# Two RWKV blocks on one core: the pieces of a slot in another order on three engines

## The chip, the cores and the metric

One core of a Trainium2 chip runs the whole program. The metric is the device time of one execution in microseconds (us), less is better. The core's engines are TensorE (PE: matmuls into PSUM, its weight loads are shown as PEld), VectorE (DVE), ScalarE (ACT), GpSimd (POOL) and SyncE (SP, which here only issues DMAs). Each engine runs its own program in order, and they meet by semaphores.

## The reference, cut to what matters

Two RWKV layers one after the other, on 16 sequences of 112 tokens and 512 channels (32 heads of 16). For one layer:

```
xa = layernorm(x);  sx = previous token of xa - xa
lo = tanh((xa + sx * maa_x) @ maa_w1)                     # five low-rank parts
x5[j] = xa + sx * (maa_stack[j] + lo[j] @ maa_w2[j])      # j = k, w, v, r, g
w = exp(-exp(time_decay + tanh(x5[w] @ td_w1) @ td_w2))
r, k, v = x5[r] @ Wr.T, x5[k] @ Wk.T, x5[v] @ Wv.T;  g = silu(x5[g] @ Wg.T)
per head and token t:  a = k_t v_t^T;  out_t = r_t (u * a + s);  s = a + w_t * s
x1 = x + (groupnorm(out) * g) @ Wo.T
xc = layernorm(x1); the same shift gives xk, xr
x = x1 + sigmoid(xr @ Wfr.T) * (square(relu(xk @ Wfk.T)) @ Wfv.T)
```

## The kernel before

The work is cut into 16 steps (8 pairs of sequences in layer 0, then the same in layer 1). A step needs a long chain of work over all engines, so the kernel runs as a software pipeline of slots, s = -2 to 17. In slot s the scan of step s runs, and around it the projections of step s+1, the layer norm, the shift and the low-rank mix of step s+2 (pieces a_..., lora_..., decay_..., mix_...), the output part of step s-1 (w_..., wo_..., c_...) and the feed-forward part of step s-2 (fk, fr, fv, c_key, c_gated, c_out). Each of PE, DVE and ACT has a function slot(s) which is the order of these pieces, written out by hand; do(piece, step) leaves out steps outside 0 to 15. All loops are unrolled, so this order is the engine's program. POOL and SP have loops of their own, which do not depend on slot(s).

The scan of a step is 16 units (i = 0 to 15, two value columns each). For each unit POOL copies the first state and multiplies key by value (L479, L481) into one of 8 ring buffers, DVE runs scan (L743, in place, with the decay in PSUM tile ps_d) and read (L750, times the receptance rec), and after every second unit PE sums over the rows (sum_mm, L595). POOL may multiply unit n when read of unit n-2 is done, and when sum_mm has freed the ring buffer. The decay in ps_d is one tile for both sequences of a step: ACT rewrites it (spread) before unit 0 and before unit 8, each time after the scan that used it last.

PE uses three PSUM tiles. ps_x is shared by key_mm, value_mm, receptance_mm, gate_mm, fk_mm (product, L494), fr_mm, fv_mm, wo_mm (L503), a_turn_mm, c_turn_mm (L513) and decay_mm (L553, L560). Each of these waits until ACT has copied out the result of the product ahead of it in PE's order; this list of waits (the last argument, `after(...)`) is written for both orders. ps_m belongs to lora_mm (L531) and mix_mm (L543): mix_mm n may start when DVE's mix_mul n-1 (L730) has read the tile, and mix_mul n fills one of two buffers xm, to which mix_add (L735) adds xa. The order of the five is w, k, v, r, g: decay_mm reads mix 0, key_mm 1, value_mm 2, receptance_mm 3, gate_mm 4. mix_mul n also waits until the product that read the buffer two mixes ago is done; mix_mul 0 of a step so waits for gate_mm of the step before it.

ACT does the copies out of PSUM (key_keep, value_keep, rec_keep, gate_keep with Silu, wo_keep, fv_keep, c_relu, c_receptance with Tanh), the layer norms' square roots (a_deviation, c_deviation, w_deviation) and scalings (a_normalise, c_normalise, a_affine, c_affine), the shifts' products (lora_in_scale, key_parts, receptance_parts), the two exponentials of the decay (decay_tanh, decay_exp, decay_out), and it issues the stores of value and gate (value_store, gate_store). When an activation's function is not in the loaded table, an ACT_TABLE_LOAD stands ahead of it, behind the piece's wait.

On DVE, c_residual (L803) waits for wo_keep and for a DMA: c_out (L822) writes x1 of step s-2, SP stores it, and only then loads the residual of step s-1 into the same tile. a_factors and c_factors (L689, L691) turn a layer norm's deviation into the factors that a_normalise and c_normalise need. SP's queue issues in order, for each unit three ahead, four DMAs of v_rep (L322), and between them the loads and stores of the step; the load of the gate of step s-1 (L342) waits in slot s for gate_store of step s, and what is behind it in SP's queue are the v_rep loads from unit 7 on.

## Time and profile before

| | |
|---|---|
| median of 3 runs | 1680.36 us (1678.76 to 1681.13) |
| the profiled execution's own time | 1679.17 us |
| its span, first to last instruction | 1677.3 us |
| PE busy | 1349.4 us (80%) |
| DVE busy | 1274.0 us (76%) |
| ACT busy | 633.4 us (38%) |
| POOL busy | 568.9 us (34%) |
| mean granted clock of TensorE | 0.896 |

The page's times are of one profiled execution. A row of the timeline gives the start, the length, the engine, the line and the operation, and in brackets how long the engine sat idle ahead of it and who released it. The next instruction of DVE starts about 0.08 us before the recorded end of the one ahead of it, so the cost of one is read from start to start.

### The profile page before, as it was taken

To read this page: it belongs to the slowest core of one execution; us is meant where nothing else is said; L and a number is where in the kernel's file an instruction comes from. 1 tells how busy PE (TensorE), PEld (TensorE's weight loads), DVE (VectorE), ACT (ScalarE), POOL (GpSimd) and SP (SyncE) were. 2 spreads that over 40 slices of the span, in tenths; PEclk is the share of its full clock that TensorE was granted. 3 is DMA by queue.
4 is the path that set the end of the run, shared out by engine and by line. 5 is a ranking of instruction groups with operands and counts; after the bars stand their busy time and mean duration, and the time that the engine had idled before them with its cause. 6 is when DMAs were issued, how large, how long until landed. Compare 5 with 4: busy or idle time off the path is not lost.

```text
span 1677.3 us, 20264 instructions
## 1 busy us (share of the span) xinstructions
PE 1349.4 (80%) x7360; PEld 982.7 (59%) x7360; DVE 1274.0 (76%) x1123; ACT 633.4 (38%) x1205; POOL 568.9 (34%) x516
## 2 busy tenths in 40 slices
PE   5868779789697978969798787978969797895585
PEld 5756566575565657556565656657556565753243
DVE  3297968779686887868788786877978688789831
ACT  2422343343433324443342534334343333424234
POOL 0144433334333333333334332333433334335400
PEclk9987889899898998989899898989989898996778
DMA  7453644435254444835446383444525344354410
GB/s 284 110 127 106 167 110 123 122 107 158 77 148 118 120 129 121 273 97 149 120 114 166 95 226 98 122 133 107 148 78 152 113 127 117 99 156 131 122 44 11
DMA packets 256659, 215.06 MB, mean 128 GB/s; under 512 B 107184, under 2 KB 240432, under 8 KB 254256
## 3 DMA queue, kind: packets, MB, share of 16 engines
q1 hardware_dynamic: 204336, 191.75, 41.0%
q10 hardware_dynamic: 52224, 22.02, 4.9%
q8 instruction: 58, 0.95, 0.2%
q14 instruction: 41, 0.34, 0.1%
HBM read 176.99 MB, written 36.70 MB: 127 GB/s over the span
## 4 chain that ended last, share of the span: by engine, by line
PE 39%; DVE 39%; ACT 11%; issue 8%; ACTq 2%; DMA 1%; SPq 0%; POOL 0%; DVEq 0%; POOLq 0%
PE ps_x L494 19%; DVE ring L743 14%; DVE ring L750 7%; PE ps_m L531 5%; PE ps_m L543 4%; ACT L898 3%; PE ps_x L503 3%; DVE xm L730 3%; PE ps_w L595 2%; PE ps_x L553 2%; ACTq L986 2%; PE ps_x L513 2%; ACT o_ch L898 1%; PE ps_w L615 1%; DVE o_ch L798 1%
## 5 line engine op out<-in xcount | busy, mean ns | idle before, releaser
L743 DVE TENSOR_TENSOR_SCAN ring<-ps_d,ring 128x896 f32<-128x896 f32 x256 | 515.8, 2015 | 50.8 <-ACT ps_d L898 50.8
L481 POOL TENSOR_TENSOR ring<-key,v_rep 128x888 f32<-128x888 f32 x256 | 530.5, 2072 | 21.7 <-DMA v_rep<-v_chan 21.4
L479 POOL COPY ring<-s 128x8 f32<-128x8 f32 x256 | 50.5, 197 | 1002.3 <-DVE ring L750 963.3
L750 DVE TENSOR_TENSOR ring<-ring,rec 128x896 f32<-128x896 f32 x256 | 278.8, 1089 | 0.4
L730 DVE TENSOR_TENSOR xm<-ps_m,sx 128x896 f32<-128x896 f32 x80 | 86.2, 1077 | 165.4 <-PE ps_m L543 82.7
L494 PE MATMUL ps_x<-xk,w_fk 128*128 128x224 f32 x512 | 129.6, 424 | 69.1 <-DVE xk L808 69.1
L494 PEld LDWEIGHTS ps_x<-xk,w_fk 128*128 128x128 f32 x512 | 118.4, 235 | 81.1 <-DVE xk L808 75.5
L595 PE MATMUL ps_w<-ring,con 128*32 128x224 f32 x2048 | 130.1, 374 | 36.5 <-DVE ring L750 36.0
L543 PE MATMUL ps_m<-lor,lora 128*128 128x224 f32 x640 | 153.8, 389 | 4.1 <-DVE xm L730 2.8
L543 PEld LDWEIGHTS ps_m<-lor,lora 128*128 128x128 f32 x640 | 133.1, 214 | 20.5 <-issue 11.1
L898 ACT ACT_TABLE_LOAD x85 | 109.1, 1283 | 94.6 <-issue 36.1
L513 PE MATMUL ps_x<-con,xn_c 112*128 112x112 f32 x128 | 27.7, 397 | 128.3 <-ACT gate L898 117.0
L503 PE MATMUL ps_x<-w_o,o_ch 128*112 128x512 f32 x256 | 119.2, 620 | 6.2 <-DVE o_ch L798 6.2
L531 PE MATMUL ps_m<-xm,lora 128*96 128x224 f32 x256 | 78.9, 486 | 53.4 <-DVE xm L715 53.4
L503 PE MATMUL ps_x<-w_fr,xr 128*112 128x512 f32 x256 | 113.7, 597 | 0.0
L595 PEld LDWEIGHTS ps_w<-ring,con 128*32 128x32 f32 x2048 | 55.0, 112 | 98.6 <-DVE ring L750 45.3
L503 PE MATMUL ps_x<-w_fv,kk 128*112 128x512 f32 x256 | 112.5, 592 | 0.0
L531 PEld LDWEIGHTS ps_m<-xm,lora 128*96 128x96 f32 x256 | 57.9, 232 | 80.3 <-DVE xm L715 65.3
L494 PE MATMUL ps_x<-xm,w_r 128*128 128x224 f32 x512 | 103.0, 360 | 0.0
L513 PEld LDWEIGHTS ps_x<-con,xn_c 112*128 112x128 f32 x128 | 22.5, 223 | 135.8 <-issue 123.0
L494 PE MATMUL ps_x<-xm,w_v 128*128 128x224 f32 x512 | 101.0, 356 | 0.0
L494 PE MATMUL ps_x<-xm,w_k 128*128 128x224 f32 x512 | 100.9, 355 | 0.0
(78 smaller groups left out, 1839.1 us busy)
## 6 DMA issues: line engine op xcount, KB each, us to landing
v_rep<-v_chan SPq DMA_DIRECT2D x1024, 112.0 KB, 2.7
v_chan<-v_x ACTq DMA_DIRECT2D x16, 448.0 KB, 3.6
v_head<-v_x ACTq DMA_DIRECT2D x32, 224.0 KB, 5.3
v_bh<-v_head SPq DMA_DIRECT2D x16, 448.0 KB, 3.8
g_mid<-gate ACTq DMA_DIRECT2D x16, 448.0 KB, 3.2
gate<-g_mid SPq DMA_DIRECT2D x16, 448.0 KB, 3.8
o_head<-o_bh SPq DMA_DIRECT2D x16, 448.0 KB, 2.7
o_ch<-o_head SPq DMA_DIRECT2D x16, 448.0 KB
```

The source lines that it names most:

```text
L479: nc.gpsimd.tensor_copy(tile_of(i)[:, :, :, 0], s0[p][:, :, b, jp * PAIR:(jp + 1) * PAIR]).then_inc(kv_done, 1)
L481: nc.gpsimd.tensor_tensor(tile_of(i)[:, :, :, 1:T], over_pair(key[p], b, 0, T - 1), v_rep[:, n % VRING].rearrange("p q (j t) -> p q j t", ...
L494: mm = nc.tensor.matmul(chunk(ps_x, m), w[:, c, m * P:(m + 1) * P], cols(src, c), start=(c == 0), stop=(c == CH - 1))
L503: mm = nc.tensor.matmul(ps_x[0:T, b, 0:E], seq_cols(src, c, b), w[:, c, :], start=(c == 0), stop=(c == CH - 1))
L513: mm = nc.tensor.transpose(chunk(ps_x, c)[:, b * T:(b + 1) * T], src[0:T, b * E + c * P:b * E + (c + 1) * P], ident[0:T, 0:T])
L531: mm = nc.tensor.matmul(ps_m[0:ROWS, 0, m * N:(m + 1) * N], w1[:, c, m * ROWS:(m + 1) * ROWS], cols(xx, c), start=(c == 0), stop=(c == CH ...
L543: mm = nc.tensor.matmul(chunk(ps_m, m), w2[:, j, m * P:(m + 1) * P], lor[:, (j // 3) * N:(j // 3 + 1) * N], start=True, stop=True)
L595: mm = nc.tensor.matmul(ps_w[32 * q:32 * q + 32, kk // 2, (kk % 2) * N:(kk % 2 + 1) * N], sel[:, 2 * b + th, :], two[:, :, q, :, th * TH:( ...
L730: tt(pair(xm[n % 2]), halves(ps_m), pair(sx), ALU.mult).then_inc(mix_read, 1)
L743: nc.vector.tensor_tensor_scan(state, decay, state, 0.0, ALU.mult, ALU.add).then_inc(scanned, 1)
L750: tt(tile_of(i), tile_of(i), over_pair(rec[parity(s)], i // PER_SEQ, 0, T), ALU.mult).then_inc(read_done, 1)
L898: return nc.scalar.activation(o, i, f, **kw)
```

## The change

Only the three slot(s) functions differ. No piece is changed, none is added or removed, and POOL's and SP's programs are the same. Where a piece moved from one slot to the next, its step is written with one less or one more; so some parts of the diff are a shift of the point at which a slot is cut. Besides these shifts:

- PE: sum_mm 0 stands behind value_mm, fr_mm and mix_mm 4, fv_mm behind sum_mm 0; gate_mm stands ahead of lora_mm; c_turn_mm ahead of sum_mm 5 and 6, and mix_mm 1, decay_mm and mix_mm 2 behind them.
- DVE: many pieces that stood behind a scan stand behind a read (mix_mul 2, mix_add 2, c_key_in, bonus_key, w_norm, a_factors, c_gated, c_gate, a_shift, lora_in_add); mix_mul 0 and mix_add 0 are two units later; a_statistics is earlier, a_factors one unit later.
- ACT: w_deviation stands ahead of value_keep; gate_keep stands ahead of c_deviation and lora_tanh; c_deviation ahead of lora_tanh; spread of the next step's first half ahead of decay_exp; decay_out behind receptance_parts; gate_store is in the next slot, behind c_relu; value_store behind c_receptance.

```diff
@@ TensorE: slot(s)
-                do(key_mm, s + 1)
-                do(mix_mm, s + 1, 3)
-                do(fk_mm, s - 2)
+                do(mix_mm, s + 1, 4)
                 do(sum_mm, s, 0)
-                do(value_mm, s + 1)
-                do(mix_mm, s + 1, 4)
+                do(fv_mm, s - 2)
                 do(sum_mm, s, 1)
-                do(fr_mm, s - 2)
-                do(fv_mm, s - 2)
                 do(sum_mm, s, 2)
                 do(bonus_key_mm, s)
                 do(receptance_mm, s + 1)
                 do(a_turn_mm, s + 2)
                 do(sum_mm, s, 3)
                 do(wo_mm, s - 1)
+                do(gate_mm, s + 1)
                 do(lora_mm, s + 2)
                 do(sum_mm, s, 4)
                 do(bonus_mm, s)
                 do(mix_mm, s + 2, 0)
-                do(gate_mm, s + 1)
+                do(c_turn_mm, s - 1)
                 do(sum_mm, s, 5)
-                do(c_turn_mm, s - 1)
+                do(sum_mm, s, 6)
                 do(mix_mm, s + 2, 1)
                 do(decay_mm, s + 2)
-                do(sum_mm, s, 6)
                 do(mix_mm, s + 2, 2)
                 do(sum_mm, s, 7)
+                do(key_mm, s + 2)
+                do(mix_mm, s + 2, 3)
+                do(fk_mm, s - 1)
+                do(value_mm, s + 2)
+                do(fr_mm, s - 1)
@@ VectorE: slot(s), the order after the change
+                do(read, s - 1, 14)
+                do(mix_mul, s + 1, 1)
+                do(scan, s - 1, 15)
+                do(mix_add, s + 1, 1)
+                do(read, s - 1, 15)
+                do(a_statistics, s + 2)
                 do(scan, s, 0)
                 do(mix_mul, s + 1, 2)
+                do(read, s, 0)
                 do(mix_add, s + 1, 2)
+                do(c_key_in, s - 2)
+                do(scan, s, 1)
                 do(w_mean, s - 1)
                 do(read, s, 1)
                 do(scan, s, 2)
+                do(w_centre, s - 1)
                 do(c_receptance_in, s - 2)
...
                 do(w_var, s - 1)
                 do(read, s, 3)
+                do(bonus_key, s)
+                do(mix_mul, s + 1, 3)
                 do(scan, s, 4)
+                do(mix_add, s + 1, 3)
                 do(w_reciprocal, s - 1)
                 do(read, s, 4)
+                do(w_norm, s - 1)
                 do(scan, s, 5)
                 do(read, s, 5)
+                do(mix_mul, s + 1, 4)
                 do(scan, s, 6)
                 do(mix_add, s + 1, 4)
                 do(read, s, 6)
+                do(a_factors, s + 2)
                 do(scan, s, 7)
+                do(read, s, 7)
+                do(c_gated, s - 2)
+                do(scan, s, 8)
+                do(read, s, 8)
+                do(c_gate, s - 1)
                 do(bonus_value, s)
                 do(scan, s, 9)
                 do(c_out, s - 2)
+                do(read, s, 9)
                 do(a_shift, s + 2)
                 do(scan, s, 10)
+                do(read, s, 10)
                 do(lora_in_add, s + 2)
                 do(scan, s, 11)
                 do(c_residual, s - 1)
                 do(read, s, 11)
                 do(scan, s, 12)
+                do(c_statistics, s - 1)
                 do(read, s, 12)
                 do(scan, s, 13)
                 do(c_factors, s - 1)
                 do(read, s, 13)
                 do(scan, s, 14)
+                do(mix_mul, s + 2, 0)
+                do(mix_add, s + 2, 0)
@@ ScalarE: slot(s)
-                do(key_parts, s - 2)
-                do(spread, s, 0)
-                do(decay_out, s + 1)
                 do(key_keep, s + 1)
                 do(receptance_parts, s - 2)
+                do(decay_out, s + 1)
+                do(c_relu, s - 2)
+                do(gate_store, s)
                 do(w_square, s - 1)
-                do(c_relu, s - 2)
+                do(a_deviation, s + 2)
+                do(w_deviation, s - 1)
+                do(value_keep, s + 1)
                 do(c_key, s - 2)
-                do(value_keep, s + 1)
+                do(c_receptance, s - 2)
                 do(value_store, s + 1)
-                do(w_deviation, s - 1)
-                do(a_deviation, s + 2)
-                do(c_receptance, s - 2)
                 do(a_normalise, s + 2)
                 do(fv_keep, s - 2)
                 do(spread, s, 1)
                 do(c_affine_heads, s - 1)
+                do(own_factors, s - 1)
                 do(rec_keep, s + 1)
                 do(a_affine, s + 2)
                 do(lora_in_scale, s + 2)
                 do(wo_keep, s - 1)
-                do(own_factors, s - 1)
+                do(gate_keep, s + 1)
+                do(c_deviation, s - 1)
                 do(lora_tanh, s + 2)
-                do(c_deviation, s - 1)
                 do(c_normalise, s - 1)
-                do(gate_keep, s + 1)
-                do(gate_store, s + 1)
                 do(c_affine, s - 1)
                 do(decay_tanh, s + 2)
+                do(spread, s + 1, 0)
                 do(decay_exp, s + 2)
+                do(key_parts, s - 1)
```

## Rows read from the trace of the kernel before

**Rows 1.** Stretches of the profile: busy time (x instructions) per engine, PEclk, DMA share, GB/s.
```profile
801.00:900.00 99.00, 83.15 (x462) 61.00 (x461) 79.39 (x71) 39.10 (x77) 35.57 (x32) 0.91 0.45 121
...
860.00:901.00 41.00, 40.62 (x228) 25.21 (x226) 36.55 (x31) 16.86 (x31) 16.27 (x16) 1.00 0.57 151
```
**Rows 2.** Timeline of DVE: unit 0's scan of steps 0, 1, 2, 14, 15.
```profile
82.98 2.02 DVE L743 TENSOR_TENSOR_SCAN ring<-ps_d,ring 128x896 f32<-128x896 f32 x1 [3.47 <-ACT ps_d L898]
...
158.71 2.01 DVE L743 TENSOR_TENSOR_SCAN ring<-ps_d,ring 128x896 f32<-128x896 f32 x1
...
248.52 2.02 DVE L743 TENSOR_TENSOR_SCAN ring<-ps_d,ring 128x896 f32<-128x896 f32 x1 [3.65 <-ACT ps_d L898]
...
1440.56 2.02 DVE L743 TENSOR_TENSOR_SCAN ring<-ps_d,ring 128x896 f32<-128x896 f32 x1 [3.35 <-ACT ps_d L898]
...
1524.54 2.02 DVE L743 TENSOR_TENSOR_SCAN ring<-ps_d,ring 128x896 f32<-128x896 f32 x1 [2.80 <-ACT ps_d L898]
```
**Rows 3.** Waits of DVE, 801.15 to 900.1 us: us in total, times, longest.
```profile
DVE xm L730 <- PE ps_x L494: 5.3, 1, 5.3
DVE xm L730 <- PE ps_m L543: 5.0, 1, 5.0
DVE osum L787 <- ACT osum L898: 4.4, 1, 4.4
DVE ring L743 <- ACT ps_d L898: 3.3, 1, 3.3
DVE x L803 <- DMA x<-x_in: 1.4, 1, 1.4
```
**Rows 4.** Waits of PE, 801.15 to 900.1 us.
```profile
PE ps_x L513 <- ACT gate L898: 8.4, 1, 8.4
PE ps_x L494 <- DVE xk L808: 4.0, 1, 4.0
PE ps_m L531 <- DVE xm L715: 2.7, 1, 2.7
PE ps_x L560 <- ACT v_x L898: 0.4, 1, 0.4
```
**Rows 5.** Timeline of DVE in slot 7.
```profile
800.14 1.08 DVE L750 TENSOR_TENSOR ring<-ring,rec 128x896 f32<-128x896 f32 x1
801.15 2.01 DVE L743 TENSOR_TENSOR_SCAN ring<-ps_d,ring 128x896 f32<-128x896 f32 x1
803.08 1.44 DVE L715 TENSOR_TENSOR xm<-xm,xa 128x896 f32<-128x896 f32 x1
...
846.23 1.09 DVE L735 TENSOR_TENSOR xm<-xm,xa 128x896 f32<-128x896 f32 x1
```
**Rows 6.** Timeline of POOL beside Rows 5.
```profile
801.35 0.20 POOL L479 COPY ring<-s 128x8 f32<-128x8 f32 x1 [3.22 <-DVE ring L750]
801.50 2.07 POOL L481 TENSOR_TENSOR ring<-key,v_rep 128x888 f32<-128x888 f32 x1
```
**Rows 7.** Timeline of PE in slots 7 and 8.
```profile
804.57 4.95 PE L531 MATMUL ps_m<-xm,lora 128*96 128x224 f32 x16 [2.65 <-DVE xm L715]
...
830.52 2.86 PE L543 MATMUL ps_m<-lor,lora 128*128 128x224 f32 x8
...
840.80 6.32 PE L494 MATMUL ps_x<-xm,w_k 128*128 128x224 f32 x32
...
852.67 8.00 PE L494 MATMUL ps_x<-xk,w_fk 128*128 128x224 f32 x32 [4.04 <-DVE xk L808]
```
**Rows 8.** Timeline of ACT in slot -2: table loads and the first decay.
```profile
15.32 1.28 ACT L898 ACT_TABLE_LOAD   x1
...
30.25 1.54 ACT L898 ACTIVATE wdec<-ps_x,pa 128x224 f32<-128x224 f32 x4 [1.11 <-PE ps_x L560]
```
**Rows 9.** Timeline of SP's queue behind c_out in slot 7.
```profile
800.69 0.58 SPq L350 DMA_DIRECT2D x_mid<-x  x1
...
804.35 0.32 SPq L346 DMA_DIRECT2D x<-x_in  x1
```

More of the change, by code:

```diff
@@ L824, in slot @@
             def slot(s):
+                do(read, s - 1, 14)
[4 more added lines that the diff above has]
+                do(a_statistics, s + 2)
                 do(scan, s, 0)
                 do(mix_mul, s + 1, 2)
+                do(read, s, 0)
                 do(mix_add, s + 1, 2)
+                do(c_key_in, s - 2)
+                do(scan, s, 1)
                 do(w_mean, s - 1)
-                do(read, s, 0)
@@ L831, in slot @@
-                do(scan, s, 1)
-                do(c_key_in, s - 2)
-                do(w_centre, s - 1)
                 do(read, s, 1)
                 do(scan, s, 2)
+                do(w_centre, s - 1)
                 do(c_receptance_in, s - 2)
-                do(a_statistics, s + 2)
                 do(read, s, 2)
                 do(scan, s, 3)
-                do(mix_mul, s + 1, 3)
                 do(w_var, s - 1)
                 do(read, s, 3)
+                do(bonus_key, s)
+                do(mix_mul, s + 1, 3)
@@ L843, in slot @@
                 do(scan, s, 4)
+                do(mix_add, s + 1, 3)
                 do(w_reciprocal, s - 1)
-                do(mix_add, s + 1, 3)
                 do(read, s, 4)
+                do(w_norm, s - 1)
                 do(scan, s, 5)
-                do(w_norm, s - 1)
-                do(bonus_key, s)
-                do(a_factors, s + 2)
                 do(read, s, 5)
+                do(mix_mul, s + 1, 4)
                 do(scan, s, 6)
-                do(mix_mul, s + 1, 4)
                 do(mix_add, s + 1, 4)
@@ L855, in slot @@
                 do(read, s, 6)
+                do(a_factors, s + 2)
                 do(scan, s, 7)
-                do(bonus_value, s)
-                do(read, s, 7)
-                do(scan, s, 8)
-                do(c_gate, s - 1)
-                do(c_gated, s - 2)
-                do(read, s, 8)
+                do(read, s, 7)
[3 more added lines that the diff above has]
+                do(c_gate, s - 1)
+                do(bonus_value, s)
@@ L863, in slot @@
                 do(scan, s, 9)
                 do(c_out, s - 2)
+                do(read, s, 9)
                 do(a_shift, s + 2)
-                do(read, s, 9)
                 do(scan, s, 10)
+                do(read, s, 10)
                 do(lora_in_add, s + 2)
-                do(read, s, 10)
                 do(scan, s, 11)
                 do(c_residual, s - 1)
-                do(c_statistics, s - 1)
                 do(read, s, 11)
                 do(scan, s, 12)
-                do(mix_mul, s + 2, 0)
+                do(c_statistics, s - 1)
@@ L876, in slot @@
                 do(read, s, 12)
                 do(scan, s, 13)
-                do(mix_add, s + 2, 0)
                 do(c_factors, s - 1)
@@ L881, in slot @@
                 do(scan, s, 14)
-                do(mix_mul, s + 2, 1)
-                do(read, s, 14)
-                do(scan, s, 15)
-                do(mix_add, s + 2, 1)
-                do(read, s, 15)
+                do(mix_mul, s + 2, 0)
+                do(mix_add, s + 2, 0)
             nc.vector.memset(eps[:, :], EPS).then_inc(eps_set, 1)
```

## The prediction, made before the change was run

> **What bounds the kernel now.** I read first the stretches, then DVE's timeline, the waits of DVE and PE, and the timelines of PE, ACT and SP around them. In slots 2 to 13 the pipeline is full: unit 0's scan of step 14 starts 1440.56 - 248.52 = 1192.04 us after that of step 2, 99.3 us a slot; slot 0 takes 75.7, slot 1 89.8, slot 14 84.0 [rows 2]. In such a slot PE is busy 83.2 and DVE 79.4 us of 99 [rows 1], so no engine is full: the slot is long because PE, ACT and DVE wait for each other in turn. DVE's waits are five, 19.4 us together [rows 3]; without them its own work is 99 - 19.4 = 79.6.
>
> PE's larger waits are 15.1 us [rows 4], and they cost more than their length. After them the same kind of product is slower: 8.00 us for fk against 6.32 for w_k, 4.95 for 16 products of lora where w_k's rate gives 3.2, 2.86 for 8 of a mix where it gives 1.6 [rows 7]: 1.7 + 1.8 + 1.2 = 4.7 us a slot. Where PE is busy 40.62 of 41 us its granted clock is 1.00, 2.4 GHz; over the whole slot it is 0.91, so part of it runs at 1.2 [rows 1]. PE's own work at the full level is 83.2 - 4.7 = 78.5.
>
> **The change, part by part.** Nothing is added or removed, so only waits can change. I walked one full slot of the new order with durations of the rows. Time 0 is the start of read(s-1, 14). A read is 1.0 and a scan 1.93 from start to start [rows 5]; a product of 32 matmuls is 6.2, a mix a quarter of it [rows 7]; the other pieces are 0.3 to 1.7. DVE without any wait then ends mix_add 1 at 5.3, read 15 at 6.3, c_key_in at 14.4, c_receptance_in at 22.7, w_var at 27.4, mix_mul 3 at 30.6, a_factors at 45.1, c_gate at 53.5, a_shift at 59.9, lora_in_add at 64.2, c_statistics at 71.7, and is to start c_residual at 66.2 and mix_mul 0 at 77.9; it is through at 80. Each wait of rows 3 in turn:
>
> *gate ahead of lora* (the 5.3 on w_g's product). mix_mul 0 now comes 2 units later, and gate_mm ends about 69, not behind mix_mm 0: 9 us to spare, wait gone.
>
> *gate_keep ahead of c_deviation and lora_tanh* (the 8.4 of PE and, behind it, the 5.0 of DVE on mix 1). gate_keep no longer waits for c_normalise, so c_turn_mm starts when c_normalise is done. What is late next: c_statistics 71.7, then on ACT c_deviation with its table load 73.4, lora_tanh with a load 75.2, c_normalise 76.8; PE c_turn 78.0, sum 5 and 6 79.8, mix_mm 1 81.3. DVE wants mix 1 at 81.0. Of 5.0 some 0.4 is left. lora_tanh now stands behind c_deviation; mix_mm 0 starts at 75.3 where PE is free at 74.6: a new wait of 0.7.
>
> *w_deviation ahead of value_keep* (4.4). w_var ends 27.4, w_deviation 27.8, w_reciprocal is wanted at 33.9: gone. value_keep stands behind it, so fr_mm, which needs ps_x free, starts at 28.3, not 27.2: a new 1.1 on PE.
>
> *spread ahead of decay_exp and key_parts* (3.3). Scan 15 ends at 3.9, spread 4.8, scan 0 is wanted at 7.7: gone. decay_exp follows at 6.4 and key_mm wants it at 7.2.
>
> *c_residual's DMA* (1.4). The store leaves at 800.69, the load behind it at 804.35 [rows 9], and the piece ran at 808.8 after its 1.4: 8.1 us from store to use. c_out ends at 57.9 and the store is free to leave, so the tile is there at 66.1 against 66.2: gone, with nothing to spare.
>
> *Table loads.* In slot -2 one load ahead of lora_tanh (15.32) served decay_exp too: that had none of its own at 30.25 [rows 8]. So the new order has five a slot as before (Sqrt, Tanh, Silu, Sqrt, Tanh with Exp); the one ahead of decay_exp moves ahead of lora_tanh. Cost counted above.
>
> *gate_store in the next slot, value_store later.* ACT issues gate_store at 22, behind fk's copy; SP waits for its landing until about 27. Behind it is v_rep of unit 7, wanted by POOL at 40. Nothing, under 7 us of cover at least. c_gate wants the gate at 52. The next step's v is wanted 35 us after value_store.
>
> *sum_mm 0 behind fr.* It frees buffers for unit 8 at 37; POOL wants them at 45. Nothing.
>
> *a_normalise ahead of fv_keep* is as it was, but with less room: receptance_mm needs fv_keep, which waits for a_factors (45.1) and a_normalise (46.7). It starts at 47.4 where PE is free at 47.0: 0.4.
>
> PE so has 78.5 + 1.1 + 0.7 + 0.4 + 0.4 (tanh in decay_mm, as before) + 0.3 = 81.4, with no wait long enough to be like those before the slow products.
>
> *Pieces moved from behind a scan to behind a read.* POOL's multiply starts 0.2 us after a read ends and ran 801.50 to 803.57 [rows 6]. lora_in_add, which takes both inputs from SBUF, started at 803.08 and took 1.44; mix_add at 846.23, POOL idle, took 1.09. It ended 0.95 after POOL's end: it was held until POOL was through [rows 5]. The scan (one input in PSUM) took 2.01 beside POOL all along. Eight pieces a slot are held so, some 3 us in DVE's 79.6. In the new order seven such pieces start at a read's end, ahead of POOL. No row shows that case. Lower bound: POOL waits 1 us instead, the next read meets its end and loses 0.2, and DVE drops to 79.6 - 3.0 + 1.1 = 77.7. Upper bound: POOL comes first and each is held 2.25 us. I take the lower for the seven, since DVE's next piece starts at the read's end and POOL 0.2 later. Two places are open: c_key_in straight behind mix_add 2, and the second instruction of a_factors, which starts 0.2 us after the read as POOL does: 0 to 2.25 each, so DVE is 77.7 to 82.2. The Trainium skill, page SBUF — State Buffer, section "SBUF: two separate sides", states that the pair of ports is locked for a whole instruction by whichever starts first; held pieces in the trace agree, and by it alone the seven cost nothing and the sum is the lower bound.
>
> **Sum.** The slot cannot be under PE's 81.4 nor DVE's 77.7 to 82.2. I take 82.5: PE's side and 1.1 for hand-overs and one of the two open places, as the two are close. Slots 2 to 13: 1192.0 - 12 x 82.5 = 202. Slot 0 had one long DVE wait, 9.7, for gate_mm: it becomes 66 (DVE's own work), -9.7. Slot 1 is a full one less four feed-forward pieces (some 1.4 each, as lora_in_add in rows 5): 77, -12.8. Slot 14 is one less step 16's eight pieces (some 1.1 each): 74, -10. The fill: gate_mm ahead of lora_mm and spread ahead of decay_exp bring the first scan from 83.0 to about 74.3, -8.7. The drain after 1524.54 is one chain through every engine, its order is hardly changed: 0. Together 243: 1679.17 - 243 = 1436. The profiled execution is 0.07% under the median of 1680.36, which I leave.
>
> **The rivals.**
> (a) One ring of waits is left that the walk does not show, of 5 to 8 us a slot like those of rows 3 and 4, most likely the one with the least room: a_factors held, a_normalise, fv_keep, receptance_mm late, PE slow after it. Slot 90: 1436 + 12 x 7.5 + 4 = 1530. For it: five hand-overs have under 1 us to spare. Against: each must fail by more than its neighbours' cover.
> (b) POOL wins every port lock: 9 pieces x 2.25 = 20 on DVE's 76.6, slot 97: 1679 - 12 x 2.3 - 30 (fill, slots 0, 1, 14) = 1620. Against: the 0.2 us of rows 5 and 6.
> (c) Slower: SP's queue. Its load of the gate now waits for a store behind fk's product, and v_rep of unit 7 on stand behind it; a late v_rep stops POOL, the scans, c_key_in and so the next fk. It decides from 24 us later than in the walk (7 of cover and the 16.8 gained): at 26, slot 101.5, 1679 + 12 x 2.2 = 1705. Against: the store of rows 9 let the load behind it go after 3.7 us, and that load was used 4.4 later; 24 is far from both.
> (d) The shifts cancel and the waits only change name: 1680, slot 99. Against: the five waits of rows 3 have each a named cause that is moved.
>
> **How the numbers follow.** Forecast (slot 79 to 87.5) 0.74, (a) 0.17, (b) 0.03, (c) 0.04, (d) 0.02. A microsecond of slot is 12 us of time, and 2 more in slots 1 and 14. At slot 79 (PE's waits all hidden): 1436 - 49 = 1387. At 87.5 (PE's 81.4, both open places 4.5, and a slow product of 1.7 after them): 1436 + 70 = 1506; this is the forecast's own range. The range reaches a little into (a), to slot 88: 1387 to 1513. A measurement of this kernel tells about 0.2% from no change. Faster: 0.74 + 0.17 + 0.03 = 0.94; same 0.02; slower 0.04.
>
> **What would show it.** Right: in a full slot the five DVE waits of rows 3 are gone or under 1 us; c_turn's wait for the gate is gone; PE's granted clock is near 1.00; unit 0's scans are 80 to 85 us apart; the first at 74; pieces behind a read take 1.0 to 1.1 and POOL's first copy starts a microsecond later. Wrong: a DVE wait above 3 us in every full slot, c_key_in or a_factors held for 2 us, receptance_mm idle behind fv_keep, or scans waiting for v_rep.

## The result and the profile after

The changed kernel takes 1378.49 us (median of 4 runs, 1376.1 to 1379.08) against 1680.49 of the kernel before, a ratio of 0.8202 with a 95% interval of 0.8187 to 0.8216. The forecast was 1436 and its range began at 1387, so the change won 302 us where 244 were forecast, and the time lies 8.5 us below the range.

Unit 0's scans of steps 0, 1, 2, 14 and 15 and the last scan, on DVE's timeline of the changed kernel:

```profile
74.42 2.00 DVE L743 TENSOR_TENSOR_SCAN ring<-ps_d,ring 128x896 f32<-128x896 f32 x1
...
141.26 2.00 DVE L743 TENSOR_TENSOR_SCAN ring<-ps_d,ring 128x896 f32<-128x896 f32 x1
...
214.24 2.00 DVE L743 TENSOR_TENSOR_SCAN ring<-ps_d,ring 128x896 f32<-128x896 f32 x1
...
1160.98 2.02 DVE L743 TENSOR_TENSOR_SCAN ring<-ps_d,ring 128x896 f32<-128x896 f32 x1
...
1235.31 2.01 DVE L743 TENSOR_TENSOR_SCAN ring<-ps_d,ring 128x896 f32<-128x896 f32 x1
...
1298.93 2.01 DVE L743 TENSOR_TENSOR_SCAN ring<-ps_d,ring 128x896 f32<-128x896 f32 x1
```

With [rows 2] and the two spans (1677.3 and 1376.8) this splits the 300.5 us of the profiled executions by stage:

| stage | before | after | won | forecast |
|---|---|---|---|---|
| fill, to the first scan | 83.0 | 74.4 | 8.6 | 8.7 |
| slot 0 | 75.7 | 66.8 | 8.9 | 9.7 |
| slot 1 | 89.8 | 73.0 | 16.8 | 12.8 |
| slots 2 to 13 | 1192.0 | 946.7 | 245.3 | 202 |
| slot 14 | 84.0 | 74.3 | 9.7 | 10 |
| from the scan of step 15 on | 152.8 | 141.5 | 11.3 | 0 |

A full slot is 78.0 us, not 82.5; nine of the twelve are between 77.4 and 78.6, slot 6 is 88.7, slot 9 80.2 and slot 13 76.1. Against the forecast 43 us more were won in slots 2 to 13, 11 from the scan of step 15 on and 4 in slot 1. The stretch of slot 3 (columns as in [rows 1]), and then all waits of DVE and PE in it:

```profile
292.30:370.20 77.90, 76.90 (x464) 57.30 (x460) 76.25 (x71) 38.82 (x76) 41.65 (x33) 1.00 0.57 157
```

```profile
DVE x L803 <- DMA x<-x_in: 1.4, 1, 1.4
```

```profile
PE ps_x L560 <- ACT v_x L898: 0.4, 1, 0.4
PE ps_x L513 <- ACT xn_c L898: 0.3, 1, 0.3
PE ps_x L513 <- ACT rec L898: 0.3, 1, 0.3
```

PE's waits, 15.5 us in [rows 4], are 1.0, DVE's 19.4 [rows 3] are 1.4, and only c_residual's is left of the five. Two of the signs that the prediction named for being right so did not come: this wait was to be under 1 us, and the scans were to be 80 to 85 us apart. TensorE's granted clock is 1.00 over the whole slot, where it was 0.91, and no product is slow any more. In PE's timeline fk, lora and a mix now take what w_k takes for their number of matmuls (compare [rows 7]), and c_turn, of smaller matmuls, 1.0 where it took 1.7:

```profile
292.30 6.32 PE L494 MATMUL ps_x<-xm,w_k 128*128 128x224 f32 x32
...
299.97 6.22 PE L494 MATMUL ps_x<-xk,w_fk 128*128 128x224 f32 x32
...
351.93 3.19 PE L531 MATMUL ps_m<-xm,lora 128*96 128x224 f32 x16
...
357.55 1.68 PE L543 MATMUL ps_m<-lor,lora 128*128 128x224 f32 x8
359.54 0.98 PE L513 MATMUL ps_x<-con,xn_c 112*128 112x112 f32 x8 [0.31 <-ACT xn_c L898]
```

The pieces behind a read start ahead of POOL and take 1.1 us (c_gated, which is longer, 1.22), as in [rows 5, 6] only mix_add did. Two in the whole execution were held, each behind a wait of its own: c_gate in slot 6, 2.83, and c_gated in slot 14, 3.17. At the place that the prediction left open, c_key_in (L808) straight behind mix_add 2 (L735), DVE also goes first; POOL's copy and then its multiply are held instead. DVE, then POOL:

```profile
296.16 1.09 DVE L735 TENSOR_TENSOR xm<-xm,xa 128x896 f32<-128x896 f32 x1
297.16 1.09 DVE L808 TENSOR_TENSOR xk<-xk,o_ch 128x896 f32<-128x896 f32 x1
```

```profile
296.38 0.93 POOL L479 COPY ring<-s 128x8 f32<-128x8 f32 x1 [3.08 <-DVE ring L750]
297.26 2.93 POOL L481 TENSOR_TENSOR ring<-key,v_rep 128x888 f32<-128x888 f32 x1
```

### The profile page after: what moved, and what is told of

Read it like the earlier page. It is cut to its first block, busy times and chain, and to the rows that moved or that the text cites. A ratio compares the mean times of both kernels' runs of the same rounds, so it can differ in the third digit from the quotient of the medians.

```text
span 1376.8 us, 20260 instructions
## 1 busy us (share of the span) xinstructions
PE 1264.3 (92%) x7360; PEld 933.7 (68%) x7360; DVE 1234.9 (90%) x1123; ACT 626.6 (46%) x1201; POOL 657.0 (48%) x516
## 4 chain that ended last, share of the span: by engine, by line
DVE 44%; PE 31%; DMA 10%; issue 8%; SPq 3%; POOL 3%; ACT 2%; DVEq 0%; POOLq 0%; ACTq 0%
DVE ring L743 19%; PE ps_x L494 12%; DVE ring L750 8%; PE ps_x L503 8%; PE ps_m L543 4%; DVE xm L730 3%; DVE xm L735 3%; SPq L322 3%; DMA x_mid<-x 2%; PE ps_w L595 2%; DMA x<-x_in 2%; DMA out<-x 2%; DMA x<-x_mid 2%; POOL ring L481 2%; PE ps_m L531 1%
## 5 line engine op out<-in xcount | busy, mean ns | idle before, releaser
L481 POOL TENSOR_TENSOR ring<-key,v_rep 128x888 f32<-128x888 f32 x256 | 543.1, 2121 | 31.5 <-DMA v_rep<-v_chan 31.5
L479 POOL COPY ring<-s 128x8 f32<-128x8 f32 x256 | 125.5, 490 | 609.3 <-DVE ring L750 564.3
L543 PE MATMUL ps_m<-lor,lora 128*128 128x224 f32 x640 | 141.7, 366 | 14.2 <-DVE xm L730 9.7
L543 PEld LDWEIGHTS ps_m<-lor,lora 128*128 128x128 f32 x640 | 120.2, 193 | 38.9 <-DVE xm L730 15.5
L503 PE MATMUL ps_x<-w_o,o_ch 128*112 128x512 f32 x256 | 116.8, 610 | 7.2 <-DVE o_ch L798 7.2
L503 PE MATMUL ps_x<-w_fv,kk 128*112 128x512 f32 x256 | 113.7, 597 | 0.0
L494 PE MATMUL ps_x<-xk,w_fk 128*128 128x224 f32 x512 | 104.3, 364 | 9.2 <-DVE xk L808 9.2
L503 PE MATMUL ps_x<-w_fr,xr 128*112 128x512 f32 x256 | 112.5, 592 | 0.0
L494 PEld LDWEIGHTS ps_x<-xk,w_fk 128*128 128x128 f32 x512 | 100.3, 197 | 11.2 <-DVE xk L808 10.4
L494 PEld LDWEIGHTS ps_x<-xm,w_g 128*128 128x128 f32 x512 | 96.6, 190 | 8.3 <-issue 8.3
L494 PE MATMUL ps_x<-xm,w_g 128*128 128x224 f32 x512 | 99.7, 353 | 0.6 <-ACT xa L898 0.4
L494 PEld LDWEIGHTS ps_x<-xm,w_r 128*128 128x128 f32 x512 | 98.2, 195 | 1.9
L494 PEld LDWEIGHTS ps_x<-xm,w_k 128*128 128x128 f32 x512 | 95.7, 190 | 5.0 <-issue 5.0
```

The source lines that it names most:

```text
L479: nc.gpsimd.tensor_copy(tile_of(i)[:, :, :, 0], s0[p][:, :, b, jp * PAIR:(jp + 1) * PAIR]).then_inc(kv_done, 1)
L481: nc.gpsimd.tensor_tensor(tile_of(i)[:, :, :, 1:T], over_pair(key[p], b, 0, T - 1), v_rep[:, n % VRING].rearrange("p q (j t) -> p q j t", ...
L494: mm = nc.tensor.matmul(chunk(ps_x, m), w[:, c, m * P:(m + 1) * P], cols(src, c), start=(c == 0), stop=(c == CH - 1))
L503: mm = nc.tensor.matmul(ps_x[0:T, b, 0:E], seq_cols(src, c, b), w[:, c, :], start=(c == 0), stop=(c == CH - 1))
L543: mm = nc.tensor.matmul(chunk(ps_m, m), w2[:, j, m * P:(m + 1) * P], lor[:, (j // 3) * N:(j // 3 + 1) * N], start=True, stop=True)
```

## The experiments

Each run is compared with the kernel before on the same chip. "Slot" is the distance of unit 0's scans in full slots. A line of a diff is a piece of an engine's slot(s).

### One part put back

**The gate's product and its copy.** On PE gate_mm goes back behind mix_mm 0, on ACT gate_keep behind c_normalise:

```diff
-                do(gate_mm, s + 1)        # ahead of lora_mm
+                do(gate_mm, s + 1)        # behind mix_mm 0
-                do(gate_keep, s + 1)      # ahead of c_deviation
+                do(gate_keep, s + 1)      # behind c_normalise
```

> The changed kernel with gate_mm back behind mix_mm 0 on TensorE and gate_keep back behind c_normalise on ScalarE, both as before the change; VectorE keeps the new order. Theory 1 (the gate's place is what the largest waits hung on): mix_mul 0 waits for the gate's product (done about 4 us after mix_mul 0 is wanted) and c_turn_mm for gate_keep, some 7 us later than now, so that mix 1 and VectorE behind it are late by 7 to 9 us a slot: a full slot of 85 to 87, the time 1475 to 1510. Theory 2 (mix_mul 0 now stands two units later, which covers the gate in any place): under 2 us a slot, the time under 1405.

Measured: 1487.0 us (ratio 0.885, 0.8837 to 0.8863), slot 85.5; theory 1. In slot 5 DVE waits 5.7 for the gate's product and PE 5.6 at mix_mm 0 for lora_tanh (not at c_turn, as theory 1 had it).

**gate_keep alone** (the last two lines of that diff).

> The changed kernel with gate_keep alone back behind c_normalise on ScalarE; gate_mm stays ahead of lora_mm. c_turn_mm then waits for a table load and two copies behind c_normalise, 2.3 us, and decay_exp needs a table load of its own again. Theory 1 (there is no cover behind c_turn_mm): mix 1 is 2.3 us later and a full slot 80.3 to 81, the time 1410 to 1420. Theory 2 (TensorE's waits of that length are taken back within the slot): within 5 us of 1378.5.

Measured: 1422.16 us (0.8463, 0.8451 to 0.8476), slot 81.8; theory 1, 2 us above its upper end. In slot 5 PE waits 2.6 at c_turn for the gate, DVE 3.5 for mix 1.

**spread** of the next step's first half:

```diff
-                do(spread, s + 1, 0)      # ahead of decay_exp
+                do(spread, s + 1, 0)      # behind key_parts
```

> The changed kernel with spread of the next step's first half back behind decay_exp and key_parts on ScalarE. Spread would end 1.6 to 2.9 us after scan 0 is wanted. Theory 1 (VectorE has no slack there): VectorE waits 1.6 to 2.9 us on ps_d each slot, the time 1400 to 1420. Theory 2 (the wait is given back, as TensorE gets decay_exp earlier): within 5 us of 1378.5.

Measured: 1412.24 us (0.8401, 0.8381 to 0.842), slot 80.4; theory 1. The scan waits 2.1 for spread.

**w_deviation** (with a_deviation, which shares its table):

```diff
-                do(a_deviation, s + 2)    # ahead of value_keep
-                do(w_deviation, s - 1)
+                do(a_deviation, s + 2)    # behind value_keep
+                do(w_deviation, s - 1)
```

> The changed kernel with a_deviation and w_deviation back behind value_keep on ScalarE, as they stood before. The prediction gave the end of the 4.4 us wait of w_reciprocal to this move. Theory 1 (as predicted): w_reciprocal waits again, 2 to 4 us a slot, the time rises by 25 to 55 us. Theory 2 (it ended because TensorE's new order has the value's product done earlier in the slot): w_deviation is done at 314.4 in the slot where w_reciprocal is wanted at 316.6, no wait, the time within 4 us of 1378.5.

Measured: 1379.62 us (0.8207, 0.8193 to 0.8221), as the new order; theory 2. w_reciprocal doesn't wait: this move isn't needed to end the 4.4 us of [rows 3]. The traces of this run and of the kernel before show what is enough: TensorE's product for value starts 13.8 us behind unit 0's scan where it started 18.3 behind, and value_store, whose issues took 2.2 us between value_keep and w_deviation, comes later. So w_deviation is done 22.4 us behind that scan where it was done 29.1 behind, and w_reciprocal is wanted at 24.4.

### One engine's order alone

**VectorE new**, PE and ACT as before.

> VectorE's new order alone; TensorE and ScalarE keep the order of before. Theory 1: the two waits that the gate caused are ended by TensorE's and ScalarE's order, so they stay; c_turn_mm still waits for the gate behind the layer norm, mix 1 behind it, and only the held pieces and the place of mix_mul 0 are won: a full slot of 92 to 97 us, 1590 to 1650 us. Rival: one order alone wins nothing, because the waits of the old ring only move: 1670 to 1690, with VectorE's wait for mix 1 grown by what the wait for the gate's product lost.

Measured: 1453.71 us (0.8656, 0.8642 to 0.867), far under both theories: slot 82.3. Both waits that the prediction laid to the gate's place are gone from DVE although PE and ACT keep it where it was; PE's wait at c_turn is 1.3. DVE's waits, 401.1 to 483.6 us:

```profile
DVE ring L743 <- ACT ps_d L898: 3.4, 1, 3.4
DVE x L803 <- DMA x<-x_in: 1.5, 1, 1.5
DVE osum L787 <- ACT osum L898: 0.8, 1, 0.8
```

**TensorE and ScalarE new**, VectorE as before.

> TensorE and ScalarE in the new order, VectorE in the order of before. Theory 1 (VectorE's order is worth the held pieces, some 3 us, and the two units by which mix_mul 0 moved, 2 us): a full slot of 82 to 85, the time 1435 to 1480. Theory 2 (VectorE's order is worth nothing by itself, TensorE's and ScalarE's give the whole gain): within 8 us of 1378.5.

Measured: 1550.6 us (0.9231, 0.9205 to 0.9257), slots of 90 and 91; neither theory. DVE still waits 6.0 for mix 1, and the trace shows why. DVE's timeline in slot 4:

```profile
478.13 1.09 DVE L730 TENSOR_TENSOR xm<-ps_m,sx 128x896 f32<-128x896 f32 x1 [1.58 <-PE ps_m L543]
...
482.06 1.43 DVE L735 TENSOR_TENSOR xm<-xm,xa 128x896 f32<-128x896 f32 x1
483.42 0.15 DVE L689 RECIPROCAL stc<-stc 112x2 f32<-112x2 f32 x1
483.61 0.16 DVE L691 SCALAR_TENSOR_TENSOR stc<-stc 112x2 f32<-112x2 f32 x1
...
492.74 1.09 DVE L730 TENSOR_TENSOR xm<-ps_m,sx 128x896 f32<-128x896 f32 x1 [6.03 <-PE ps_m L543]
```

c_factors (L689, L691) stands behind mix_mul 0, which waits 1.58 here, a read, a scan and mix_add 0. Behind it hang, in turn, ACT's c_normalise at 483.81 after 8.0 of waiting, PE's c_turn after 7.3, mix 1, and DVE's mix_mul 1 at 492.74: a ring through all three engines, which DVE's order closes. In the new order c_factors stands ahead of mix_mul 0.

**c_factors alone**, moved in the kernel before:

```diff
                 do(scan, s, 12)
+                do(c_factors, s - 1)
                 do(mix_mul, s + 2, 0)
                 do(read, s, 12)
                 do(scan, s, 13)
                 do(mix_add, s + 2, 0)
-                do(c_factors, s - 1)
```

> The kernel before, with one piece moved: c_factors stands behind scan 12, ahead of mix_mul 0, and not behind mix_add 0. Theory 1 (the ring of the old order closes there: mix_mul 0 waits 5.3 us for the gate's product, c_factors stands behind it, so c_normalise, gate_keep, c_turn and mix 1 are late by that, and mix_mul 1 waits 5.0): gate_keep can follow the product at once, c_turn starts some 7 us earlier, the 5.0 is gone with TensorE's 8.4, slot 91 to 95, 1560 to 1630 us. Theory 2, the prediction's step (gate_keep's place behind c_normalise and the gate's place on TensorE are what must move): within 1 us a slot, 1660 to 1681.

Measured: 1563.55 us (0.9278, 0.9224 to 0.9333), slots of 88 to 94; theory 1. This one line wins 116 of the 302 us. In a full slot PE's wait for the gate and DVE's for mix 1 are gone; what is left of DVE's, 421.25 to 513.52:

```profile
DVE xm L730 <- PE ps_x L494: 4.5, 1, 4.5
DVE osum L787 <- ACT osum L898: 4.4, 1, 4.4
DVE ring L743 <- ACT ps_d L898: 2.1, 1, 2.1
DVE x L803 <- DMA x<-x_in: 1.7, 1, 1.7
```

**The reverse**: in the new order mix_mul 0 behind scan 13, ahead of c_factors.

```diff
                 do(scan, s, 13)
+                do(mix_mul, s + 2, 0)
                 do(c_factors, s - 1)
                 do(read, s, 13)
                 do(scan, s, 14)
-                do(mix_mul, s + 2, 0)
                 do(mix_add, s + 2, 0)
```

> The new order, with mix_mul 0 one unit earlier, behind scan 13 and ahead of c_factors. Theory 1 (the same ring, now from the other side): mix_mul 0 waits some 1.8 us for mix 0, c_factors and with it c_normalise, c_turn and mix 1 are late by 2 to 3, and mix_mul 1 waits for mix 1: slot 81 to 84, 1415 to 1465 us. Theory 2 (the gate's moves alone keep the ring open): 77.5 to 79 a slot, 1375 to 1392.

Measured: 1433.62 us (0.8533, 0.852 to 0.8546), slot 82.1 to 84 but for slot 6; theory 1. DVE waits 5.5 in two waits for mixes 0 and 1, PE 3.0 at c_turn.

**VectorE new, and spread**: the run of VectorE's order alone, and in ACT's old order only spread's move.

> VectorE's new order, and of ScalarE's new order only spread of the first half ahead of decay_exp; TensorE and the rest of ScalarE as before. Theory 1 (in the run of VectorE's order alone the scan's wait of 3.4 for spread is what is left): slot 82.3 - 3.4 + up to 1 = 79 to 80, 1405 to 1425 us; the moves of the gate on TensorE and ScalarE are then worth 1 to 2 us a slot at most once VectorE's order is new. Theory 2 (the gate's waits grow into the room): 81 to 82.3, 1435 to 1454.

Measured: 1419.68 us (0.8456, 0.8429 to 0.8483), slot mostly 80 to 81, most of them above theory 1's slot, the time inside its range. 261 of the 302 us come without any move of gate_mm or gate_keep. What is left in slot 5 is w_reciprocal's 2.2 and c_turn's 2.0 for the gate.

### Which loop sets the slot

**More TensorE**: the fifth mix's matmuls twice (same numbers).

```diff
-                for m in range(CH):
+                for m in [*range(CH)] * (2 if n == 4 else 1):
```

> The new order, with the four matmuls of the fifth mix done twice (the second pass writes the same numbers): 1.5 us more of TensorE in every slot, and nothing else. Theory 1 (in the new order TensorE's own loop is 77.5 us, 0.5 under the slot of 78.0): the slot becomes 77.5 + 1.5 = 79.0, 1.0 more in some 14 slots, 1390 to 1396 us. Theory 2 (VectorE alone sets the slot and TensorE has slack): 1377 to 1382. Theory 3, the sum of the prediction, in which TensorE's small waits come on top of its own work: each hand-over is late by 1.5 and the slot grows to 80 or more, over 1400.

Measured: 1409.58 us (0.8388, 0.8374 to 0.8402), slots of 79.8 to 81.5 but for slots 6 and 13: 2.2 more for 1.5 of work, not the 1.0 of theory 1; by its time theory 3. But DVE's busy time had grown by 2 as well, nearly all of it in c_gated (L818), 3.15 us in place of 1.22. DVE and then POOL in slot 5:

```profile
495.83 3.15 DVE L818 SCALAR_TENSOR_TENSOR xn_c<-xn_c,xk 112x1024 f32<-112x1024 f32 x1 [0.31 <-ACT xk L898]
```

```profile
495.65 0.20 POOL L479 COPY ring<-s 128x8 f32<-128x8 f32 x1 [1.10 <-DVE ring L750]
495.81 2.09 POOL L481 TENSOR_TENSOR ring<-key,v_rep 128x888 f32<-128x888 f32 x1
```

A wait of 0.31 let POOL's multiply start 0.02 us ahead of c_gated, and DVE was held until it was through.

**The same with c_gated behind scan 8**, where POOL has ended:

```diff
                 do(read, s, 7)
-                do(c_gated, s - 2)
                 do(scan, s, 8)
+                do(c_gated, s - 2)
```

> The fifth mix's matmuls twice, as in the run before with them, and c_gated behind scan 8 instead of behind read 7. There c_gated waited 0.3 us for ScalarE and then took 3.15 us instead of 1.22, POOL's multiply having started first, and the slot had grown by 2.2. Theory 1 (the lost port lock is what cost more than TensorE's 1.5): behind the scan c_gated takes 1.2 again, the slot is 78.5 to 79.2, 1385 to 1395 us. Theory 2 (TensorE's own 78.5 and its waits make the slot of 80.2): nothing changes but DVE's busy time, 1405 to 1412.

Measured: 1392.89 us (0.8296, 0.8278 to 0.8314), seven of twelve slots between 78.98 and 79.10; theory 1. c_gated takes 1.20. So 1.2 of the 2.2 us came with c_gated being held, and the rest is PE's own loop: 77.47 + 1.52.

**More VectorE, at w_var**: its reduction three times (same numbers).

```diff
+                for r in range(2):
+                    nc.vector.tensor_reduce(ovar[:, :], ...).then_inc(o_twice, 1)
+                    dve.wait_ge(o_twice, nth(2, s, r + 1))
                 nc.vector.tensor_reduce(ovar[:, :], ...).then_inc(o_var, 1)
```

> The new order, with the reduction of w_var done three times (the same numbers): some 3.5 us more of VectorE in every slot, which brings it from 76.4 to 79.9, the 80 of the prediction's walk. It makes the case that the prediction had summed. Theory 1 (the slot is the longer of two loops): VectorE's 79.9 and c_residual's wait of up to 1.4, so 80.0 to 81.5 a slot, 1378.5 + 16 x 3.5 = 1434 or less by up to 20, so 1412 to 1436 us, and TensorE's waits do not add. Theory 2 (TensorE's waits of 1.1, 0.7 and 0.4 come back and the two engines' hand-overs add): 82.5 a slot or more, 1445 or more.

Measured: 1456.43 us (0.8669, 0.8643 to 0.8696), by its time theory 2, but the slots are two kinds, 81 to 82 and 84 to 86 by turns, and the run decides nothing by itself. w_var's place makes w_deviation, value_keep and with it fr_mm 3.2 us late in both kinds. In a short slot of 81.2 this costs next to nothing: DVE's 80.0 and its 0.9 for the residual make 80.9. In a long one of 85.0 c_gated was held to 3.16 behind a wait of 0.30, and DVE waited 1.3 for a mix. So an engine's late hand-overs can add to the slot by way of a held piece.

**More VectorE, at w_mean**: the same loop around w_mean's reduction.

> The new order, with the reduction of w_mean done three times (the same numbers): some 2.1 us more of VectorE in every slot, at a place from which no ScalarE or TensorE piece with little room hangs (in the run with w_var three times the fr product waited 3.2 us for the move behind w_deviation). Theory 1 (the slot is the longer of VectorE's loop and TensorE's): 78.0 + 2.1 = 80.1 in every full slot, c_gated at 1.2, 1378.5 + 16 x 2.1 = 1412, so 1406 to 1416 us. Theory 2 (the hand-overs add, as the prediction had them): 81.2 or more, over 1424.

Measured: 1408.8 us (0.8387, 0.8373 to 0.8401), slots of 79.9 to 80.4 but for slots 6, 7, 9 and 13; theory 1. The stretch of slot 4 and PE's largest wait in it (the added lines shift line numbers, L504 and L902 are L503 and L898):

```profile
374.80:454.79 79.99, 77.23 (x464) 57.22 (x460) 78.50 (x74) 38.81 (x76) 41.75 (x33) 1.00 0.55 151
```

```profile
PE ps_x L504 <- ACT v_x L902: 1.7, 1, 1.7
```

The prediction's wait of fr_mm for value_keep is here, with 1.7 us, and costs nothing: the slot is DVE's 78.5 and its 1.2 for the residual, 0.3 under the slot's 80.0.

### The port of POOL and VectorE

**Four pieces back behind a scan**, bonus_key, w_norm, c_gated and c_gate:

```diff
                 do(read, s, 4)
-                do(w_norm, s - 1)
                 do(scan, s, 5)
+                do(w_norm, s - 1)
```

and the same for bonus_key at scan 4, c_gated at scan 8, c_gate at scan 9.

> The changed kernel with four pieces of VectorE that take two inputs from SBUF (bonus_key, w_norm, c_gated, c_gate) put back from behind a read to behind the next scan; nothing else moves. Theory 1 (held pieces): behind a scan each is held until GpSimd's multiply ends, 1.4 us in place of 1.0, as before the change; of that w_norm and c_gated had cost the read behind them 0.12 each. VectorE's own 76.6 of a 78.0 slot become 77.9, TensorE (77.0 and 1.0 of waits) cannot hide it, so a full slot is 79.3 and the time 18 us more than 1378.5: 1390 to 1400. Theory 2 (only the order between the engines counts, TensorE bounds the slot): within 4 us of 1378.5, a full slot 78.0. If the pieces take 1.4 but the slot stays 78.0, theory 1 holds for the pieces and TensorE is the bound.

Measured: 1381.77 us (0.8217, 0.8196 to 0.8238), slot mostly 77.6 to 78.3; by its time theory 2; the 18 us more did not come. Only w_norm is held in every full slot, with 1.46 us; the other three nearly always take 1.06 to 1.23, as POOL is through when they start. So DVE is busy 76.7 in slot 3 and not 76.3: behind a read or behind a scan, these four places differ by 0.4 us a slot. A scan now waits 0.4 for POOL, and c_residual's wait fell from 1.4 to 0.3 in slot 3 (in the other full slots, but for 5 and 6, it is 1.1 at most).

**c_residual behind read 11** and not ahead of it:

```diff
                 do(scan, s, 11)
-                do(c_residual, s - 1)
                 do(read, s, 11)
+                do(c_residual, s - 1)
```

> The changed kernel with c_residual one place later on VectorE, behind read 11 in place of ahead of it, so that the residual's DMA has 1.0 us more. Theory A (VectorE bounds the slot, its only wait is 1.4 us on that DMA): the wait falls to 0.4, a full slot from 78.0 to 77.0 and the time by 12 to 14 us, to about 1365. Theory B (TensorE with its own 77.0 and the two waits that it always has, 0.4 on the decay's tanh and 0.3 on the copy of the receptance, is the bound at 77.7): the wait falls but the slot only to 77.7, the time by 3 to 5 us, and a wait of VectorE on TensorE appears.

Measured: 1378.94 us (0.8202, 0.8183 to 0.8221), with slots of 77.47 and 78.91; neither theory's time. Both orders of DVE and POOL stand in this one trace. Where the DMA is in time, c_residual starts ahead of POOL, the slot is 77.47, and DVE waits 0.7 to 0.8 for a mix of PE instead, as theory B has it. Where c_residual still waits 0.3 to 0.5, POOL starts first and holds it, and the slot is 78.91. One of each, DVE, then POOL:

```profile
352.95 1.23 DVE L803 TENSOR_TENSOR x<-x,xn_c 112x1024 f32<-112x1024 f32 x1
...
430.67 3.14 DVE L803 TENSOR_TENSOR x<-x,xn_c 112x1024 f32<-112x1024 f32 x1 [0.29 <-DMA x<-x_in]
```

```profile
353.03 1.20 POOL L479 COPY ring<-s 128x8 f32<-128x8 f32 x1 [1.11 <-DVE ring L750]
...
430.65 2.07 POOL L481 TENSOR_TENSOR ring<-key,v_rep 128x888 f32<-128x888 f32 x1
```

### SP's queue, and a faster version

**Five loads of layer 1's weights later.** In slot 6 SP stands still from 549.7 to 554.96 in front of the load of lora, which waits for mix 4, and what is behind it comes late. SP's timeline of the changed kernel:

```profile
548.66 1.08 SPq L306 DMA_DIRECT2D ffn_st<-ffn_in  x1
554.96 0.33 SPq L361 DMA_DIRECT2D lora<-lora_in  x1
```

The five places, put into one line here:

```diff
-                if (t, n) == (6, 5):      # lora;  w_v (6, 6), w_r (6, 10), w_g (6, 14), w_fv (9, 9)
+                if (t, n) == (6, 8):      # lora;  w_v (6, 13), w_r (6, 15), w_g (7, 3), w_fv (9, 13)
```

> The changed kernel with SyncE's loads of the second layer's weights spread out: the low-rank table (2 MB) behind unit 8 of slot 6 in place of 5, the weights of v, r, g behind units 13 and 15 of slot 6 and unit 3 of slot 7, the last feed-forward weight behind unit 13 of slot 9. In the changed kernel slot 6 takes 88.7 us against 78.0 of its neighbours: SyncE waits 5.3 us for mix 4 ahead of the table's load, and the load then delays v_rep, the store of o and its load. Theory (the 10.7 us are this): slot 6 comes to 78 to 80, the time falls by 8 to 11 us to about 1369. Rival (the step between the layers costs it wherever the loads stand, by their bytes): slot 6 shorter, another slot longer, the time within 3 us of 1378.5.

Measured: 1371.9 us (0.8159, 0.8144 to 0.8175): slot 6 falls from 88.7 to 80.1, slot 9 from 80.2 to 78.0, and no other slot grows by more than 0.8. That is the theory, with 6.6 us won where it had 8 to 11.

**On top of that, the store of x1 ahead of unit 10's four v_rep loads.**

```diff
+                    if n == 10:
+                        do(store_x, t - 2)
                     if n + VRING < UNITS:
```

> The new order with the five late loads of layer 1's weights in SP's program (as in the run before on the weights), and SP stores x1 ahead of the four loads of v_rep in unit 10, not behind them. Theory 1: the store leaves some 0.6 us earlier, with nothing ahead of it in the queue, so the residual is there in time, c_residual's wait of 1.4 goes, and the slot falls from 78.0 to TensorE's 77.5: 6 to 8 us under the 1371.9 of the loads alone, 1363 to 1367 us. Rival: the load's way, not the store's place, sets the wait, and nothing is won: 1370 to 1374.

Measured: 1379.2 us (0.8204, 0.8191 to 0.8216); neither, it is slower by 7. The store leaves at once (499.24), but the load of the residual now stands behind the four loads: it is issued at 503.01 and used at 509.17, 6.2 us later, where it had been 3.8. c_residual waits 2.0.

**Instead, c_gate behind scan 9** (with the later loads):

```diff
-                do(c_gate, s - 1)
                 do(bonus_value, s)
                 do(scan, s, 9)
+                do(c_gate, s - 1)
```

> The new order with the five late loads of layer 1's weights, and c_gate behind scan 9 instead of behind read 8, so that POOL's unit 10 isn't held, SP's four loads behind it go earlier and the store of x1 with them. Theory 1: c_residual's wait falls from 1.4 to some 0.3, the slot from 78.0 to TensorE's 77.5: 5 to 8 us under 1371.9, so 1364 to 1368 us. Rival: TensorE has 0.3 to 0.5 us of waits that follow VectorE, so the slot stays: 1370 to 1374.

Measured: 1367.06 us (0.8136, 0.812 to 0.8151); theory 1 by its time, and the fastest of all: 11.4 us under the changed kernel, 18.6% under the kernel before. c_residual's wait doesn't fall to 0.3 but, in the slots but 6, from 0.9 to 2.1 down to 0 to 1.2. Six of the twelve full slots are 77.47 long. Slot 4, one of them, with DVE's and PE's waits:

```profile
372.43:449.90 77.47, 76.78 (x464) 57.35 (x460) 76.38 (x71) 38.91 (x76) 41.01 (x33) 1.00 0.56 156
```

```profile
DVE x L803 <- DMA x<-x_in: 0.8, 1, 0.8
```

```profile
PE ps_x L560 <- ACT v_x L898: 0.4, 1, 0.4
PE ps_x L513 <- ACT rec L898: 0.2, 1, 0.2
```

PE is busy 76.8 and waits 0.6 for its own products' copies. The slot is 77.47 with this wait of DVE, 0.84, and it is 77.47 in slot 9 too, where the residual is in time and DVE waits 0.8 for a mix of PE.

## Why the prediction was wrong, point by point

**The sign held, and so did the main mechanism.** The slot was long for its waits; with the waits gone the slow products went too and the granted clock is 1.00. Fill and slots 0 and 14 came within 0.9 us of their forecasts, the seven places ahead of POOL and the five table loads as forecast, both open places cost nothing, and the ring of rival (a), POOL's wins of (b) and the late v_rep of (c) in steady slots did not come.

**The step that failed** is the sum of PE's side, 78.5 + 1.1 + 0.7 + 0.4 + 0.4 + 0.3 = 81.4, and the 1.1 more "for hand-overs". Where no wait of DVE comes on top, PE's loop measures 77.47, with nothing to add for hand-overs.
- PE's own work is 76.8 to 77.0, not 78.5. c_turn too had been slow after its 8.4 of waiting, and the stretch of [rows 1] held 18 matmuls of w_o where a slot has 16. The groups of PE's lines before, 801 to 900 us, and after:

```profile
L503 PE MATMUL ps_x<-w_o,o_ch 128*112 128x512 f32 x18 | 8.1, 597 | 0.0
...
L513 PE MATMUL ps_x<-con,xn_c 112*128 112x112 f32 x8 | 1.7, 397 | 8.4 <-ACT gate L898 8.4
```

```profile
L503 PE MATMUL ps_x<-w_o,o_ch 128*112 128x512 f32 x16 | 7.1, 598 | 0.0
...
L513 PE MATMUL ps_x<-con,xn_c 112*128 112x112 f32 x8 | 1.0, 266 | 0.3 <-ACT xn_c L898 0.3
```

  That is 1.0 and 0.7, the whole of a difference of 1.5 to 1.7.
- The waits of 1.1, 0.7 and 0.4 are those of a faster PE for a DVE at 80: the walk has DVE through at 80, near its 79.6 with the held pieces, while the sum took DVE without them. In the changed kernel's slot 3 none of the three is there; c_turn waits 0.3 instead. Of the engine that sets the slot only such waits count as it meets at its own pace; the other's are slack. With DVE lengthened at w_mean the wait of fr_mm returned (1.7) and the slot was still DVE's loop alone; with PE lengthened the slot was PE's alone, 78.99.
- DVE is busy 76.3, under the lower bound's 77.7: the 3.0 of held pieces went and the 1.1 set against it did not come.

The sum is too long by 1.7 of work, 2.2 of waits and 1.1 of hand-overs, and too short by the 0.5 that c_residual costs (below): 4.5 us a slot, from 82.5 to 78.0, or 54 in slots 2 to 13. Slots 6, 9 and 13, which the prediction counted as any other, gave 11 of it back on balance.

**Where the two large waits went.** The prediction gave the 5.3 to the gate's place on PE and the 8.4 and 5.0 to gate_keep's on ACT. That was not the whole cause. mix_mul 0's wait of 5.3, and the pieces behind it, held c_factors, and c_factors held c_normalise, c_turn and mix 1. DVE and then ACT in the kernel before:

```profile
819.79 1.09 DVE L730 TENSOR_TENSOR xm<-ps_m,sx 128x896 f32<-128x896 f32 x1 [5.32 <-PE ps_x L494]
...
825.28 0.16 DVE L691 SCALAR_TENSOR_TENSOR stc<-stc 112x2 f32<-112x2 f32 x1
```

```profile
825.48 1.52 ACT L898 ACTIVATE xn_c<-x,stc 112x512 f32<-112x512 f32 x2 [13.57 <-DVE stc L691]
```

The move of c_factors alone takes the 8.4 and the 5.0 away; TensorE's and ScalarE's new order, with all of the gate's moves, does not (7.3 and 6.0 are left). The prediction's walk has c_factors in its new place, and so the right times, but does not name it. It is right that in the new order the gate's moves are needed: undone they cost 109 us. But that price holds beside the other moves of TensorE and ScalarE only: with all of TensorE's undone too, and of ScalarE's all but spread, the time is 1419.68, 41 us over the changed kernel. The parts do not add: VectorE's order alone wins 226, the other two engines' 130, together 302.

**w_deviation** was named for the 4.4; moved back, it costs nothing, as the value product's earlier place and value_store's later one are enough. In the run with TensorE's and ScalarE's order alone the wait is gone as well, with VectorE's alone it is 0.8, with c_factors alone moved it is 4.4 still. **spread** was named for 3.3; undone it costs 2.4 a slot, as forecast in kind. **c_residual's** 1.4 was to go with nothing to spare, and it stayed. The prediction let the store leave when c_out ends, with 8.1 us from store to use. In the changed kernel the store leaves 0.6 behind c_out's end, behind four v_rep loads, and the use comes 8.8 later, as the load leaves 5.0 behind the store where it left 3.7 behind before [rows 9]; why it took longer to leave is not shown. SP's queue, and then c_out and c_residual, in the changed kernel:

```profile
337.72 2.44 SPq L322 DMA_DIRECT2D v_rep<-v_chan  x4
340.20 0.58 SPq L350 DMA_DIRECT2D x_mid<-x  x1
...
345.24 0.32 SPq L346 DMA_DIRECT2D x<-x_in  x1
```

```profile
338.41 1.20 DVE L822 SCALAR_TENSOR_TENSOR x<-xn_c,x 112x1024 f32<-112x1024 f32 x1
...
349.02 1.23 DVE L803 TENSOR_TENSOR x<-x,xn_c 112x1024 f32<-112x1024 f32 x1 [1.41 <-DMA x<-x_in]
```

The four v_rep loads ahead of the store wait for POOL's unit 10, which c_gate holds. With c_gate elsewhere the store leaves 0.1 behind c_out and not 0.8 (slot 4 of the two runs with later loads), and the wait falls from 1.7 to 0.8. The wait costs the changed kernel 0.5 us a slot, between DVE's 78.0 and PE's 77.47.

**The drain** was forecast unchanged and won 11.3: the last slot is 63.6 and not 69.5, what follows the last scan 77.9 and not 83.3. VectorE's order alone brings the latter to 79.5, the other two engines' order alone to 83.0; which of its pieces does it was not tried.

## What to carry to other kernels

Where an engine waits, look at what stands behind the waiting piece in that engine's program and who waits for that: here one small piece, moved ahead of one wait and the four pieces between, was worth 116 us. For two engines that feed each other, sum each one's loop by itself and take the longer; waits that the shorter one has are slack as long as they make no piece of the longer one lose its start. To learn which loop it is, add a known amount of work to one engine at a place with room, and look at the slot and at every piece whose length changed.
